# Two pairs prepared ahead of each feed-forward, twelve heads packed in two tiles, and a ring for the padded input

### What does this kernel compute?

```python
h = tok(x)                                   # depthwise convolution over 7 tokens, pointwise, layer norm, relu
h = h + causal_attention(layernorm(h))       # 12 heads, values less the mean of a 50257 x 192 table
h = h + ffn0(layernorm(h))                   # 192 -> 768, gelu, 768 -> 192; 6 class tokens take gated experts
h = h + attention(layernorm(h))              # 12 heads of 16 features, softmax, W_out and b_out
h = h + ffn1(layernorm(h))                   # 192 -> 768, gelu, 768 -> 192

def _L1_attn_ref(x, W_qkv, b_qkv, W_out, b_out):
    xh = x.reshape(b, n, h, hd)
    qkv = jnp.einsum('bnhd,hde->bnhe', xh, W_qkv) + b_qkv
    q, k, v = jnp.split(qkv, 3, axis=-1)
    scores = jnp.einsum('bihd,bjhd->bhij', q, k) / scale
    p = jax.nn.softmax(scores, axis=-1)
    attn = jnp.einsum('bhij,bjhd->bihd', p, v)
    return attn.reshape(b, n, f) @ W_out + b_out
```

### What does the change do?

Three things are done. (1) In the last steps of the stage ahead of a feed-forward, pairs 0 and 1 are normalised (steps 27 and 28), centred, and their end columns copied; pair 0 is also transposed and split. The feed-forward then starts its own work with the transposes of pair 1, and VectorE with the statistics of pair 2. (2) In attention a normalised head takes 17 columns, not 32, so that twelve heads fill 204 columns: one tile of 128 and one of 76. The folded output weights are laid out to match. (3) The padded input is held as a ring of 24 images, not 32; the last 8 images are loaded to the first places once these have been read. Some semaphores are merged to make room.

```diff
-        x_pad = sb("x_pad", [DC, 2, B, LP])
+        x_pad = sb("x_pad", [DC, 2, XSLOTS, LP])
...
+        NORM_AT, CENTRE_AT, TURN_AT, SPLIT_AT = B - 5, B - 4, B - 2, B - 1
...
-                sp.dma_start(x_pad[:, c, 2 * QUAD:B, HALO:HALO + L], x_v[:, c, 2 * QUAD:B]).then_inc(rest_in, 16)
+                sp.dma_start(x_pad[:, c, 2 * QUAD:XSLOTS, HALO:HALO + L], x_v[:, c, 2 * QUAD:XSLOTS]).then_inc(rest_in, 16)
...
+            sp.wait_ge(conv_step, TAP_STEPS * 3)
+            for c in range(2):
+                sp.dma_start(x_pad[:, c, 0:B - XSLOTS, HALO:HALO + L], x_v[:, c, XSLOTS:B]).then_inc(late_in, 16)
...
+            def pre_normalise(u):
+                for i in range(PAIR):
+                    nc.vector.bn_stats(pre_stats[:, i], h[:, u * PAIR + i, :])
+                    dve.drain()
+                    ins = nc.vector.bn_aggr(pre_mv[:, u, i], pre_stats[:, i])
+                ins.then_inc(pre_stats_step, 1)
+                dve.wait_ge(pre_stats_step, 2 * PRE + u + 1)
+                nc.vector.tensor_scalar(pre_mv[:, u, :, 1], pre_mv[:, u, :, 1], EPS_LN, None,
+                                        ALU.add).then_inc(pre_stats_ready, 1)
+
+            def pre_centre(u):
+                dve.wait_ge(pre_rstd_ready, 2 * PRE + u + 1)
+                for i in range(PAIR):
+                    nc.vector.tensor_scalar(pre_xf[u][:, i, 0:D], h[:, u * PAIR + i, :], pre_mv[:, u, i, 0:1],
+                                            pre_rstd[:, u, i:i + 1], ALU.subtract, ALU.mult).then_inc(pre_xf_ready, 1)
+
+            def pre_split():
+                dve.wait_ge(pre_x_in_bank, PRE + 1)
+                hi, lo = pre_hi[:].rearrange("p c t -> p (c t)"), pre_lo[:].rearrange("p c t -> p (c t)")
+                nc.vector.tensor_copy(hi, y_ps[:]).then_inc(pre_hi_ready, 1)
+                dve.wait_ge(pre_hi_ready, PRE + 1)
+                nc.vector.tensor_tensor(lo, y_ps[:], f32(hi), ALU.subtract)
...
+            def pre_turn():
+                pe.wait_ge(ypre_ready, B)
+                pe.wait_ge(pre_ends_ready, 2 * PRE + 1)
+                for i in range(PAIR):
+                    for c in range(2):
+                        at = PAIR * L * c + L * i
+                        ins = nc.tensor.transpose(y_ps[:, at:at + L], pre_xf[0][:, i, L * c:L * c + L], ident[:])
+                ins.then_inc(pre_x_in_bank, 1)
...
-            normalise(0, 0)
-            normalise(1, 1)
-            centre(0, 0)
             normalise(2, 0)
-            split_x(0, 0)
-            centre(1, 1)
-            normalise(3, 1)
             split_x(1, 1)
             centre(2, 0)
+            normalise(3, 1)
...
-            transpose_x(0, 0)
+            transpose_x(1, 1)
             hidden(0, 0)
-            transpose_x(1, 1)
             hidden(1, 1)
...
+        NORM_AT, CENTRE_AT, TURN_AT, SPLIT_AT = B - 5, B - 3, B - 1, B
...
                 if 0 <= t - 3 < B:
                     add_to_h(t - 3)
+                if t in (NORM_AT, NORM_AT + 1):
+                    pre_normalise(t - NORM_AT)
+                if t in (CENTRE_AT, CENTRE_AT + 1):
+                    pre_centre(t - CENTRE_AT)
+                if t == SPLIT_AT:
+                    pre_split()
...
-                for g in range(GR):
-                    ins = nc.tensor.transpose(groups(OT)[:, g],
-                                              on[k % 2][:, ROWS * g:ROWS * g + ROWS].rearrange("l p d -> l (p d)"), ident[:])
+                packed = on[k % 2][:].rearrange("l h d -> l (h d)")
+                for t, n in enumerate(PACK):
+                    ins = nc.tensor.transpose(bank[0:n, OT, L * t:L * t + L], packed[:, 128 * t:128 * t + n], ident[:])
                 ins.then_inc(ot_in_bank, 1)
...
-                for g in range(GR):
-                    ins = nc.tensor.matmul(bank[:, Y, 0:D], ot[k % 2][:, g, :], mvo[:, g, :], start=(g == 0),
-                                           stop=(g == GR - 1))
+                for t, n in enumerate(PACK):
+                    ins = nc.tensor.matmul(bank[:, Y, 0:D], ot[k % 2][0:n, t, :], mvo[0:n, t, :], start=(t == 0),
+                                           stop=(t == 1))
                 ins.then_inc(y_in_bank, 1)
```

More of the change, by code:

```diff
@@ L16 @@
 NQUAD = B // QUAD
+PAIR = 2
+NPAIR = B // PAIR
+XSLOTS = B - 2 * QUAD
 TAP_STEPS = 2 * (TAPS - 1)
@@ L74, in mixing_phase @@
         raw1, raw2, w1, w2 = keep["raw1"], keep["raw2"], keep["w1"], keep["w2"]
-        wte_acc = sb("wte_acc", [L, NACC, WR * D])
+        pre_stats, pre_mv, pre_rstd = keep["pre_stats"], keep["pre_mv"], keep["pre_rstd"]
+        pre_xf, pre_hi, pre_lo = keep["xf"], keep["xs_hi"], keep["xs_lo"]
+        pre_stats_step, pre_stats_ready, pre_rstd_ready = keep["pre_stats_step"], keep["pre_stats_ready"], keep["pre_rstd_ready"]
+        pre_xf_ready, pre_ends_ready = keep["pre_xf_ready"], keep["pre_ends_ready"]
+        pre_x_in_bank, pre_hi_ready = keep["pre_x_in_bank"], keep["pre_hi_ready"]
+        PRE = 0
+        wte_acc = keep["wte_acc"]
         w3 = sb("w3", [L, 3, GW], F32R)
-        x_pad = sb("x_pad", [DC, 2, B, LP])
+        x_pad = sb("x_pad", [DC, 2, XSLOTS, LP])
         taps = sb("taps", [DC, 2, TAPS])
@@ L132, in mixing_phase @@
         rest_in = sem("rest_in")
+        late_in = sem("late_in")
         ff_in = sem("ff_in")
@@ L301, in step, with pre_rstd_of @@
                 feed_forward_low(k)
+            def pre_rstd_of(u):
+                pool.wait_ge(pre_stats_ready, 2 * PRE + u + 1)
+                nc.gpsimd.tensor_tensor(pre_rstd[:, u, :], pre_mv[:, u, :, 1], nhalf[:].to_broadcast([L, PAIR]),
+                                        ALU.pow).then_inc(pre_rstd_ready, 1)
             def feed_forward_low(k):
+                if NORM_AT <= k < NORM_AT + 2:
+                    pre_rstd_of(k - NORM_AT)
                 if k == FF_AT:
@@ L331, in convolve @@
                 first, last = conv_images(run)
+                slots = slice(first % XSLOTS, first % XSLOTS + last - first)
                 for i in range(lo, hi):
@@ L338, in convolve @@
                         dve.wait_ge(conv_step, TAP_STEPS * run + i - 1)
-                    nc.vector.scalar_tensor_tensor(dst, x_pad[:, c, first:last, t:t + L], taps[:, c, t:t + 1], dst,
+                    nc.vector.scalar_tensor_tensor(dst, x_pad[:, c, slots, t:t + L], taps[:, c, t:t + 1], dst,
                                                    ALU.mult, ALU.add).then_inc(conv_step, 1)
@@ L424, in take_fix @@
             def take_fix():
-                dve.wait_ge(nneg_ready, 1)
+                dve.wait_ge(wqk_sq, 3)
                 dve.wait_ge(fix_in_bank, 1)
@@ L433, in add_fix @@
                                         ALU.add).then_inc(h_fixed, 1)
-            def spread(k):
+            def pre_normalise(u):
[18 more added lines that the diff above has]
+                nc.vector.tensor_tensor(lo, y_ps[:], f32(hi), ALU.subtract)
+            def spread(k):
+                if k in (NORM_AT, NORM_AT + 1):
+                    dve.wait_ge(h_fixed, 1)
+                    pre_normalise(k - NORM_AT)
+                if k in (CENTRE_AT, CENTRE_AT + 1):
+                    pre_centre(k - CENTRE_AT)
+                if k == SPLIT_AT:
+                    pre_split()
                 if k == FF_AT:
@@ L577, in tap0, with pre_double_ends @@
                 lo, hi = conv_images(run)
+                slots = slice(lo % XSLOTS, lo % XSLOTS + hi - lo)
                 for c in range(2):
-                    nc.scalar.activation(conv_part(run, c), x_pad[:, c, lo:hi, 0:L], ACT.Identity,
+                    nc.scalar.activation(conv_part(run, c), x_pad[:, c, slots, 0:L], ACT.Identity,
                                          scale=taps[:, c, 0:1]).then_inc(tap0_ready, 1)
+            def pre_double_ends(u):
+                act.wait_ge(pre_xf_ready, PAIR * (2 * PRE + u + 1))
+                nc.scalar.activation(pre_xf[u][:, :, D:2 * L], pre_xf[u][:, :, L:D], ACT.Copy).then_inc(pre_ends_ready, 1)
             def feed_forward_high(k):
+                if k in (CENTRE_AT + 1, CENTRE_AT + 2):
+                    pre_double_ends(k - CENTRE_AT - 1)
                 if k == FF_AT - 2:
-                    act.wait_ge(ff_in, 16 * (FF_LOADS + 1))
+                    act.wait_ge(ff_in, 16 * (FF_LOADS + 2))
                     nc.scalar.activation(w1[:, W1_HI, :], raw1[:, 0, :], ACT.Copy).then_inc(ff_hi, 1)
@@ L611, in step @@
                         act.wait_ge(rest_in, 32)
+                    if run == XSLOTS // QUAD + 1:
+                        act.wait_ge(late_in, 32)
                     tap0(run)
@@ L747, in step @@
                     correction()
+                if k == TURN_AT:
+                    pre_turn()
+            def pre_turn():
[6 more added lines that the diff above has]
+                ins.then_inc(pre_x_in_bank, 1)
             def average():
                 pe.wait_ge(ypre_ready, AVG_AT + 3)
-                pe.wait_ge(share_set, 1)
-                pe.wait_ge(tail_in, 16)
```

(116 more changed lines are left out.)

54 lines of the change are left out of this document (23 added, 31 removed).

### Where does the old version spend its time?

One profiled execution on the slowest core, in us unless ns is written; L12 is line 12 of the kernel. 1 busy time (PEld: TensorE's weight loads), 2 busy tenths in 40 slices (PEclk: granted clock), 3 DMA queues, 4 the chain that ended last, 5 costly groups with the idle time before them and its releaser, 6 DMA issues. The chain is left out here.

```text
span 1021.0 us, 24009 instructions
## 1 busy us (share of the span) xinstructions
PE 953.1 (93%) x9262; PEld 842.9 (83%) x9262; DVE 741.7 (73%) x2231; ACT 592.5 (58%) x1825; POOL 358.2 (35%) x281
## 2 busy tenths in 40 slices
PE   1889999999999999999978999986999999699998
PEld 1678888888888888888858999985888888599997
DVE  6888788888888867865537765745777776478884
ACT  2575776676576564665535464443656665366563
POOL 2256677756754444544413221202011220011110
PEclk9899999999999999999998999997999999999999
DMA  7657778897750000000019000002000000000000
GB/s 186 147 138 140 159 145 156 170 178 146 150 112 1 1 1 1 2 1 2 1 8 259 1 2 1 1 5 57 3 3 3 3 3 2 2 15 26 25 31 31
DMA packets 24875, 59.18 MB, mean 58 GB/s; under 512 B 3398, under 2 KB 16315, under 8 KB 24508
## 3 DMA queue, kind: packets, MB, share of 16 engines
q0 software_dynamic: 7056, 38.54, 19.1%
q1 hardware_dynamic: 17708, 19.12, 7.7%
HBM read 54.21 MB, written 3.15 MB: 56 GB/s over the span
## 5 line engine op out<-in xcount | busy, mean ns | idle before, releaser
L564 ACT ACTIVATE probs<-s_ps,nmax 128x128 f32<-128x128 f32 x384 | 141.2, 435 | 2.4 <-DVE nmax L393 2.3
L558 ACT ACTIVATE probs_t<-ring 128x512 f32<-128x512 f32 x96 | 50.4, 598 | 130.5 <-PE ring L703 130.5
L1166 ACT ACTIVATE gf_f<-hid_ps_f,b 128x256 f32<-128x256 f32 x192 | 79.5, 465 | 80.0 <-PE hid_ps_f L1245 78.7
L274 POOL TENSOR_TENSOR rstd<-mv,nhalf 128x1 f32<-128x1 f32 x32 | 59.8, 1870 | 162.7 <-DVE mv L355 162.7
L393 DVE CUSTOM_DVE_ANT_0 s_ps<-s_ps,mask 128x128 f32<-128x128 f32 x384 | 99.1, 322 | 22.3 <-PE s_ps L677 21.1
L288 POOL TENSOR_TENSOR probs<-probs,rinv 128x1536 f32<-128x1536 f32 x32 | 93.5, 2921 | 46.9 <-DVE rinv L401 46.9
L960 POOL TENSOR_TENSOR rstd_f<-mv_f,nhalf 128x2 f32<-128x2 f32 x32 | 31.7, 990 | 219.0 <-DVE mv_f L1003 219.0
L564 ACT ACTIVATION_READ_ACCUMULATOR probs<-s_ps,nmax 128x1 f32 x384 | 106.1, 276 | 0.0
L339 DVE SCALAR_TENSOR_TENSOR conv<-x_pad,taps,conv 96x512 f32<-96x512 f32 (+1 forms) x108 | 104.4, 987 | 1.8 <-ACT conv L579 1.8
L572 ACT ACTIVATE g<-ring 128x512 f32<-128x512 f32 (+1 forms) x160 | 93.1, 609 | 0.8 <-PE ring L717 0.8
L1552 ACT ACTIVATE probs_t_a<-bank_a 128x384 f32<-128x384 f32 x128 | 55.6, 490 | 62.4 <-PE bank_a L1613 62.4
(11 more groups left out here) (195 smaller groups left out, 2643.9 us busy)
## 6 DMA issues: line engine op xcount, KB each, us to landing
wte_acc<-in_wte POOLq DMA_DIRECT2D x49, 768.0 KB, 9.8
cls_a<-in_a SPq DMA_DIRECT2D x10, 576.0 KB, 11.2
out<-h SPq DMA_DIRECT2D x16, 192.0 KB, 2.0
x_pad<-in_x SPq DMA_DIRECT2D x2, 1152.0 KB, 19.1
g<-in_w_o SPq DMA_DIRECT2D x1, 1152.0 KB, 6.3
g<-in_w_o SPq DMA_DIRECT2D x2, 576.0 KB, 9.8
raw<-in_ffn_w SPq DMA_DIRECT2D x2, 576.0 KB, 7.3
x_pad<-in_x SPq DMA_DIRECT2D x4, 192.0 KB, 6.9
```

The lines of the kernel that those rows point to most:

```text
L564: ins = nc.scalar.activation(probs[:, q, i, :], s_ps[:, j, L * (i % HG):L * (i % HG) + L], ACT.Exp, bias=nmax[:, q, i:i + 1], scale=-1.0, ...
L1166: ins = nc.scalar.activation(gf[:, c, :], hid_ps[i][:, T2 * (c % 2):T2 * (c % 2) + T2], ACT.Gelu, bias=b1[:, c:c + 1])
```

### What were the times without the change?

| | before |
|---|---|
| median of three runs | 1021.95 us (1020.88 to 1022.25) |
| profiled execution's own time | 1022.78 us |
| span in the profile | 1021.0 us |
| TensorE matmuls (PE) busy | 953.1 us (93%) |
| TensorE weight loads (PEld) busy | 842.9 us (83%) |
| VectorE (DVE) busy | 741.7 us (73%) |
| ScalarE (ACT) busy | 592.5 us (58%) |
| GpSimd (POOL) busy | 358.2 us (35%) |

### Did it help?

Change in run time: -2.9%.

| | before | after |
|---|---|---|
| median | 1021.41 us (1020.88 to 1022.25, 4 runs) | 992.01 us (991.69 to 992.63, 4 runs) |
| ratio | | 0.9712, 95% interval 0.9695 to 0.9729 |
| profiled execution's own time | 1022.78 us | 992.63 us |
| span in the profile | 1021.0 us | 990.8 us |

The account below looks back on a forecast made before the run. TensorE was taken to bound the kernel in all three places touched. Gains of 15 + 8.5 + 8 us less 2.5 us of costs made 29 us, so 993 us, between 986 and 1003.

Parts of the forecast that it names:

- TensorE works without a gap in an attention step: Attention steps: one transpose and two output-product passes fewer take 0.47 us off a 5.6 us step, 15 us over 32 images.
- The mis-sized term is the product: Attention step, output product: six passes become four, claimed to save 0.36 us of the 0.47 us a step.
- VectorE can just follow: Attention step: VectorE idles 0.53 us ahead of the add to h and about as long ahead of the next maxima.
- ScalarE has more room: Attention step: ScalarE was claimed to have more room than VectorE to follow the shorter step; no size given.
- The starts of the feed-forwards gain 8.5 and 8 us: Openings of both feed-forwards: pair 0 ready at the start saves 8.5 us in the first, another 8 us in the second.
- 3.6 + 1.5 + 1.5 us of waits: First feed-forward's start: TensorE's idle time removed before its first transposes, first hidden product and second unit's product.
- up to 2.5 us of clock: First feed-forward's start: up to 2.5 us more if TensorE's clock stays up, first products taking 0.39 us, not 0.58.
- About 1 us of hand-over: First feed-forward's start: with pair 0 ready, only the hand-over of the blocks is left, some 1 us.
- Costs of 2.5 us: Subtracted from the gains: four more transposes per stage, 0.6 us each time, and VectorE's last attention steps, perhaps 2 us.
- The ring gives nothing: Padded input: the ring moves loads far ahead of their use, so it was claimed to change nothing.
- By which it would have ended slower: Attention and stage ends: VectorE's maxima chain sets the step, packing gives nothing, preparation adds about 5 us per stage: 1032 us; chance of slower 0.03.

### Why was the prediction right?

The cause of the gain is TensorE's time, in two halves of nearly one size. With the packing of the heads alone the kernel took 1007.2 us, with the prepared pairs (and the ring of the input) alone 1007.4 us, for 1022.3 us before: 15.1 and 14.8 us, 29.9 us together, for the 29.4 us measured with both. The predicted 993 us, 29 us less, was met (992.0 us). The mechanism was right; that the sum came out so near was luck, since its terms were off by up to 2 us each and these cancelled: 13.4 us in the attention stage for 15, 9.2 and 10.1 us at the starts for 8.5 and 8, and costs of 2.6 us in the trace for 2.5.

- *TensorE works without a gap in an attention step, and one transpose and two passes fewer take 0.47 us out of it, 15 us over 32 images.* The mechanism held; the size was 0.44 us: steps of 5.14 us for 5.58, and 13.4 us in the stage with the packing alone. The mis-sized term is the product: six passes take 0.95 us, so two are 0.32 us and not 0.36. And not all 32 steps gained: the first four, ahead of the first output product, did not get shorter. The passes cost the same with 76 rows as with 128: six took 0.95 us, four take 0.63 us, 0.16 us each in both, and each of the stage's loads for the product, with 128 rows or with 76, lasted 0.186 to 0.193 us. That hangs together with the Trainium skill, page "TensorE: Matmul & The Clock Gate", section "LDWEIGHTS (loading the stationary operand)", by which the load's time goes by the columns and not by the contraction; the loads of this case, all of 128 columns, agree.
- *VectorE can just follow, ScalarE has more room.* Right. VectorE's idle time ahead of the add to h fell from 18.9 us in the run to 1.5 us, and only 0.55 us of idle time a step are left, ahead of the maxima. A further cut of TensorE's work behind the transposes of the maxima would presumably meet VectorE next; no run shows it. With ScalarE's copy of the heads made 0.11 us longer again, the ratio to before was 0.9707 for 0.9712.
- *The starts of the feed-forwards gain 8.5 and 8 us: 3.6 + 1.5 + 1.5 us of waits, up to 2.5 us of clock.* They gained 9.2 and 10.1 us. About 1 us of hand-over was left as foreseen (TensorE idle 1.43 and 0.72 us), and the clock did stay up, 1.00 over the first unit for 0.50 and 0.68 before; the prediction had taken part of that only. TensorE's idle time at the starts fell by 6.2 us (7.65 to 1.43) and 6.5 us (7.24 to 0.72); the sum had 6.6 us for the first. Filling TensorE's pauses before with idle transposes kept the clock at 1.00 too and shortened the starts by 3.0 and 2.0 us in the trace, with all waits for VectorE and ScalarE left in place (2.6 us in the medians of the whole kernel, between 1.5 and 4.7). So of the 19.3 us, 12.7 us are removed idle time and 4 to 5 us are clock; what is left includes the transposes of pair 0, now done in the stage ahead.
- *Costs of 2.5 us.* About right in size. In attention the preparation alone made the stage 2.1 us longer, and both parts together gave 10.8 us there where packing alone gave 13.4 us. The reason given, work beyond VectorE's idle time, was not exact: the statistics stand behind the add to h, where VectorE has 0.55 us, and delay the maxima by the rest, 0.57 us in a step of 5.58 us and 0.58 us in a step of 5.14 us, in each of two steps. With some 0.4 us behind the last scores that is about 1.5 of the 2.1 us; the other 0.6 us lie in the stage's second step, where TensorE ran longer at the lower clock, and were in no term of the sum. The first stage, charged with 0.6 us for four transposes (those of pair 0, moved there from the feed-forward's start), ended at the same place (529.2 us, 529.1 before); among the traces of the four trial kernels this mark lies between 528.7 and 529.8 us, so 0.6 us can't be seen there.
- *The ring gives nothing.* Nothing is seen, within that spread; it was not run by itself.
- *By which it would have ended slower: VectorE's chain sets the attention step, and the preparation adds to the path.* The first did not hold, or packing alone would not have given 15.1 us; the second held in the attention stage for about 1.5 of the 5 us, and in the first stage nothing of it can be seen.

What the prediction left out is small: a head of 17 columns has no padding to clear, so GpSimd's memset of two tiles, 0.78 us, fell away from the attention stage's set-up, for the end of which VectorE waits. The memset, VectorE's first row of the stage and TensorE's first transposes, before:

```profile
691.93 0.78 POOL L1457 MEMSET on_a<- 128x384 f32 x2
...
693.10 0.36 DVE L1486 BATCH_NORM_STATS2 stats_a<-h 128x6 f32<-128x192 f32 x1 [4.05 <-POOL nmax_a L1458]
...
695.11 0.88 PE L1638 MATMUL bank_a<-ident,xp_a 128*128 128x128 f32 x3 [3.85 <-DVE xp_a L1509]
```

after:

```profile
683.57 0.36 DVE L1561 BATCH_NORM_STATS2 stats_a<-h 128x6 f32<-128x192 f32 x1 [3.32 <-POOL nmax_a L1531]
...
685.93 0.88 PE L1751 MATMUL bank_a<-ident,xp_a 128*128 128x128 f32 x3 [0.68 <-ACT mvo_a L1667]
```

It waits 3.32 us for 4.05. Half of that was lost again in this trace: folding the output weights now takes twelve passes for six, the granted clock stood at 0.51 during them, and TensorE's first transposes waited for ScalarE's copy of the folded weights, 2.36 us behind VectorE's first row for 2.01 us before. With the packing alone, where the clock during the folding was 0.89, that distance was 2.00 us and nothing was lost. So the stretch from the first pair's add to the first scores is 0.2 us shorter, not 0.7.

### What carries over to other kernels?

Where two stages meet, look at the first instructions of the next one for work that needs only what was finished long ago, and do it in the last steps of the stage in front: a pause of 4 us there cost its own length, the waits behind it, and some products at the lower clock. Padding in a layout can cost whole passes of the engine that sets the step; dense packing was worth what those passes take in the rows, and the next engine in line had as much idle time. Extra work put into a loop's last steps was hidden only by the idle time at the very place in the engine's order where it stood, not by the engine's idle time in sum. And before a difference between two traces is put down to a change, compare the granted clock over the same stretch: here it moved stretches by 0.6 to 1 us that the change does not touch.

### What did the runs show that had not been expected?

The statistics of the prepared pairs cost the same, 0.57 and 0.58 us a step, whether a full step is 5.58 us with 1.08 us of idle time on VectorE or 5.14 us with 0.55 us.

Transposes of the identity alone, 28 in 3.25 us and 10 in 1.25 us, kept TensorE's granted clock at 1.00 (2.4 GHz) until the products came, where the pause without them had ended at 0.50 (1.2 GHz). This had been set down as a theory only.

In all traces the clock falls to 0.50 around the set-up of the attention stage, and the length of the stage's second step goes with the moment at which it rises again: 6.4 us after the first scores and 4.49 us in the kernel before, 7.1 and 4.81 us with the pauses filled, 7.6 and 5.08 us with the preparation alone, 8.3 and 5.40 us after the whole change. No edit changes the work of that step.
